# Stores of 128 partitions instead of 125 to a routed table

### Which function is being tuned?

```python
def reference(x, ...):
    h = _L0_tok_ref(x, L0_tok_weights)          # 7 taps: sum of x * tanh(conv); 250 tokens are left
    h = h + _L0_attn_ref(_layernorm(h), Wk, bk, Wq, bq, Wv, bv)
    h = h + _L0_ffn_ref(_layernorm(h), W1, b1, W2, b2, Wg, bg)
    return h

def _L0_ffn_ref(x, W1, b1, W2, b2, Wg, bg):
    xf = x.reshape(Bs * Ns, Ds)
    idx = jnp.argmax(xf @ Wg + bg, axis=-1)
    for e in range(num_experts):
        h = jax.nn.relu(xf @ W1[e] + b1[e])
        y = h @ W2[e] + b2[e]
        out = jnp.where((idx == e)[:, None], y, out)
    return out.reshape(Bs, Ns, Ds)
```

### Which lines change?

The indirect stores of a group take all 128 partitions of `rows` and `row_at` instead of the first 125. A bounds check at the last row of the table goes with them. Both tiles are filled once at the start, so that partitions 125 to 127 of `row_at` hold NOWHERE (1 << 20), which is above the bound: those three rows are skipped. The kernel goes on writing partitions 0 to 124 as before.

```diff
-        CONSTS = 21
+        CONSTS = 23
...
             pool.memset(padding_rows[:, TOKEN:ROW].bitcast(UINT32), NOWHERE).then_inc(padding_made, 1)
+            pool.memset(row_at[:, :, :], NOWHERE).then_inc(consts_made, 1)
+            pool.memset(rows[:, :, :, :], 0.0).then_inc(consts_made, 1)
             pool.memset(ones_bf[:, :], 1.0).then_inc(consts_made, 1)
...
                 for j in range(TILES):
                     pool.indirect_dma_start(
-                        out=routed, out_offset=bass.IndirectOffsetOnAxis(ap=row_at[0:HALF, g.of(2), j:j + 1], axis=0),
-                        in_=rows[0:HALF, g.of(2), j, :], in_offset=None).then_inc(routed_out[g.of(2)], 16)
+                        out=routed, out_offset=bass.IndirectOffsetOnAxis(ap=row_at[:, g.of(2), j:j + 1], axis=0),
+                        in_=rows[:, g.of(2), j, :], in_offset=None,
+                        bounds_check=PADDING + 127, oob_is_err=False).then_inc(routed_out[g.of(2)], 16)
```

### Where does the old version spend its time?

One profiled execution on the slowest core, in us unless ns is written; L12 is line 12 of the kernel. 1 busy time (PEld: TensorE's weight loads), 2 busy tenths in 40 slices (PEclk: granted clock), 3 DMA queues, 4 the chain that ended last, 5 costly groups with the idle time before them and its releaser, 6 DMA issues. The chain is left out here.

```text
span 413.8 us, 8428 instructions
## 1 busy us (share of the span) xinstructions
PE 354.6 (86%) x1921; PEld 250.9 (61%) x1922; DVE 283.6 (69%) x957; ACT 265.8 (64%) x727; POOL 285.1 (69%) x448
## 2 busy tenths in 40 slices
PE   7889988979979888897997998778868699999980
PEld 5355745646546565573664656557647498888870
DVE  1978887877966878786796687845663466666650
ACT  4567956857857677675785777638633466666640
POOL 2446348677694786866868478754788778888882
PEclk9999999999999999998998899959995989999996
DMA  7900001011110110110110001021132523333310
GB/s 202 331 25 29 0 27 51 18 36 26 34 45 13 38 36 22 45 26 25 29 30 18 15 11 26 14 68 26 44 82 66 139 79 91 84 96 88 100 45 0
DMA packets 31911, 22.53 MB, mean 54 GB/s; under 512 B 7315, under 2 KB 29526, under 8 KB 31760
## 3 DMA queue, kind: packets, MB, share of 16 engines
q1 hardware_dynamic: 24528, 13.90, 12.3%
q0 software_dynamic: 7360, 8.37, 7.1%
HBM read 13.29 MB, written 9.38 MB: 55 GB/s over the span
## 5 line engine op out<-in xcount | busy, mean ns | idle before, releaser
L1142 PE MATMUL conv_bank<-xT,tokw 128*128 128x500 f32 x224 | 113.2, 604 | 6.9 <-DVE prod L798 5.9
L541 POOL DMA_INDIRECT routed<-rows,row_at x64 | 77.4, 1209 | 23.6 <-issue 23.6
L798 DVE TENSOR_TENSOR prod<-conv_bank,xT 128x500 f32<-128x500 f32 x112 | 73.7, 669 | 19.9 <-ACT conv_bank L634 18.4
L580 POOL DMA_INDIRECT out_dram<-done_rows,token_at x70 | 70.0, 1000 | 12.9 <-issue 7.5
L634 ACT ACTIVATE conv_bank<-conv_bank 128x500 f32<-128x500 f32 x112 | 64.4, 576 | 13.5 <-PE conv_bank L1142 13.5
L526 POOL TENSOR_TENSOR prod<-prod 128x500 f32<-128x500 f32 x48 | 59.7, 1245 | 11.0 <-DVE prod L798 7.9
L1142 PEld LDWEIGHTS conv_bank<-xT,tokw 128*128 128x128 f32 x224 | 37.0, 192 | 29.0 <-issue 16.4
L642 ACT ACTIVATE m<-h_bank,norm 125x128 f32<-125x128 f32 x64 | 24.1, 456 | 23.7 <-POOL norm L511 23.7
L725 ACT ACTIVATE xs<-tl 128x128 f32<-128x128 f32 x70 | 33.9, 484 | 6.5 <-DMA tl<-routed 6.5
L1007 DVE TENSOR_TENSOR res<-tl,b_s 128x128 f32<-128x128 f32 x70 | 21.0, 300 | 23.1 <-PE conv_bank L1251 11.3
L660 ACT ACTIVATE qT<-q_bank,bq_s 128x500 f32<-128x500 f32 x16 | 10.9, 678 | 27.5 <-PE q_bank L1163 27.5
(11 more groups left out here) (207 smaller groups left out, 893.0 us busy)
## 6 DMA issues: line engine op xcount, KB each, us to landing
tl<-routed SPq DMA_DIRECT2D x70, 65.5 KB, 1.9
x_in<-in_x_dram SPq DMA_DIRECT2D x16, 256.0 KB, 2.8
out_dram<-done_rows,token_at POOLq DMA_INDIRECT x70, 2.3
w_s<-in_L_ffn_W_dram SPq DMA_DIRECT2D x1, 1024.0 KB, 5.6
w_s<-in_L_ffn_W_dram SPq DMA_DIRECT2D x2, 512.0 KB, 7.1
b_s<-in_L_ffn_b_dram SPq DMA_DIRECT2D x1, 1024.0 KB, 8.9
routed<-rows,row_at POOLq DMA_INDIRECT x64, 3.3
routed<-padding_rows SPq DMA_DIRECT2D x9, 65.5 KB, 2.8
```

Source lines behind the costliest of these rows:

```text
L541: pool.indirect_dma_start(out=routed, out_offset=bass.IndirectOffsetOnAxis(ap=row_at[0:HALF, g.of(2), j:j + 1], axis=0), in_=rows[0:HALF, ...
L580: pool.indirect_dma_start(out=out_rows, out_offset=bass.IndirectOffsetOnAxis(ap=token_at[:, j.of(RING):j.of(RING) + 1], axis=0), in_=done_ ...
L798: dve.tensor_tensor(prod[:, g.of(2), k].rearrange("p (b t) -> p b t", b=PER), w, xT[:, g.of(2), :, k:k + L], ALU.mult).then_inc(conv_mul, 1)
L1142: pe.matmul(conv_bank[n][:, 0:GT], tokw[:, k, :], xT[:, g.of(2), :, TAPS - 1:TX], start=True, stop=True).then_inc(conv_mm, 1)
```

### How long did it take before?

| | |
|---|---|
| time, median of 3 runs | 410.34 us (410.27 to 415.78) |
| span of the profiled execution | 413.8 us |
| mean granted TensorE clock | 0.945 |
| TensorE busy | 354.6 us (86%) |
| GpSimd busy | 285.1 us (69%) |
| VectorE busy | 283.6 us (69%) |
| ScalarE busy | 265.8 us (64%) |
| 64 stores to the table | 77.4 us on GpSimd, mean 1209 ns, first and last start 61.4 and 316.9 us; landing after 3.3 us (median) |
| one group's first store, and the next group's | start at 178.85 and 197.69 us; 0.30 us idle between the stores of a group |
| 70 stores to the output | 70.0 us on GpSimd, mean 1000 ns, first and last start 293.1 and 405.0 us; landing after 2.3 us (median) |

### Faster or slower?

New time over old: 0.9635, so faster.

The changed kernel takes 397.79 us (median of 4 runs, 396.76 to 399.92) beside 412.07 us for the kernel before (4 runs, 410.27 to 415.78): a ratio of 0.9635, 95% interval 0.9562 to 0.9708. The profiled executions span 413.8 us before and 398.1 us after, 15.7 us less; each is the longest of its four runs (415.78 and 399.92 us), so what follows takes apart 15.7 us and not the 14.3 us between the medians.

The account below looks back on a forecast made before the run. The prediction took a loop through GpSimd, holding four table stores, to set the 18.9 us group period. Saving 4 x 0.195 = 0.78 us over about 14 groups gave 10.9 us, likeliest 399.5 us, range 396 to 410.5.

Parts of the forecast that it names:

- the loop: Group stage: four table stores lie wholly in a loop through GpSimd that sets the group's period, some 6 us of it.
- The direction: Whole kernel: faster by over 2% (below 402.1 us), chance 0.62; within 2%, 0.35; slower by over 2%, 0.03.
- the price of a store: Table stores on GpSimd: 128 partitions wide, each takes 0.195 us less, 993 ns instead of 1188 ns.
- the earlier landing: Table stores landing earlier take most of VectorE's 1.21 us wait, but that wait is hidden before ScalarE's; counted as nothing.
- a comparison with the output stores: GpSimd's 128-partition output stores take 993 ns against 1188 ns to the table, and land in 2.3 us instead of 3.3.
- The term that was mis-sized: Table stores in the group stage: 4 x 0.195 = 0.78 us a group, over about 14 of 16 groups 10.9 us.

### Why the time fell: the stores were in the loop, and 125 was an awkward width

**What was forecast, and what held.** The prediction was 399.5 us, 10.9 us below the 410.34 us that the kernel before had shown by then; the kernel takes 397.79 us, 14.3 us below the 412.07 us measured before it. It said that the four table stores of a group lie in a loop through GpSimd (row numbers, four stores, the next group's normalization, then ScalarE, VectorE and TensorE to the next row numbers), and that each store would fall from 1188 to 993 ns. The direction and the loop held, and the price of a store nearly: the median store takes 974 ns.

**The main cause, shown.** The time fell because stores 128 partitions wide hold GpSimd for 974 ns each instead of 1188, and four of them stand in the loop: each group takes 0.89 us less at the same clock, 10.7 us over the twelve groups ahead of the first slots of part two. In the same twelve groups TensorE's half-speed stretches are gone, 5.4 us more. Two runs pin it to the width: with the bounds check alone and 125 partitions the kernel took 416.3 us where the kernel before took 415.0, and with 128 partitions, no check and every row written it took 398.3 us. Two more pin it to the place: with 0.95 us of small GpSimd operations put behind the short stores the kernel took 417.3 us, and with the same operations ahead of the wait for the row numbers it took 398.3 us. (The kernel before took 415.0 us beside all four.) In the first of these the stores still landed after 2.3 us instead of the 3.3 us of before, so the earlier landing gives nothing by itself, as forecast. VectorE did wait for that landing before (15.7 us in all), but it had to wait for ScalarE right behind it anyway.

**Why 125 is slow.** This was taken from a comparison with the output stores, without a reason. Stores of eight widths in one kernel gave it: 125 partitions took 1209 ns, 128 took 1005, 126 took 1015, 124 took 1344 and 127 took 2574. The length follows neither the number of rows nor the rows left over, but in the main the largest divisor up to 16 (where that is 16, it falls a little with the rows: 1005, 962 and 936 ns for 128, 112 and 96). The sizes of the DMA packets in the trace agree. Before, the table stores left 960 packets of 4,192 bytes (8 rows) and 320 of 524 bytes (1 row), which is 15 and 5 for each store: 125 rows as five shares of 25, each three eights and one. After, it is 960 of 4,192 bytes and 64 of 2,632: sixteen shares of 8, one of them with three skipped rows. In the Trainium skill, "DMA: Bandwidth & Descriptors", in the section "Why a DMA increments its semaphore by 16 and not by 1", the number of DMA engines that share a transfer is given in just this way: the ucode "picks the largest k ≤ 16 that divides both of those dim sizes". By that rule 128 goes to 16 engines, 125 to 5 and 127 to 1, and the order of all eight times agrees with it. The page adds that some direct copies issued by GpSimd are dealt out by sixteenths rounded up instead; the indirect stores here did not behave so (125 rows as sixteenths rounded up would be fifteen shares of 8 and one of 5, and no packet of 5 rows stands in the trace of before). What the trace does not show directly is on which engines the packets ran.

**The term that was mis-sized.** The prediction counted 4 x 0.195 = 0.78 us in about 14 groups, 10.9 us. Measured at full clock it is 0.89 us, since the idle time ahead of a group's first store fell too (0.62 to 0.55 us) and a store gained 0.21 to 0.24 us; and it was gained in twelve groups, 10.7 us. That 10.7 us lies so near 10.9 us is luck: the gain of a group was put too low and the number of groups too high. In the groups behind the twelve, where the slots of part two run beside, nothing was gained in sum: from there to the end the kernel took 150.5 us after and 149.4 us before. Why is open. With 128 partitions, every row written and no check the same stretch took 149.4 us, and with the additions ahead of the wait 147.6 us, so a difference of 1 us there is within what these traces spread.

**The term that was left out: TensorE's clock.** The prediction took a group as 18.9 us and had no term for the clock. That was one of three at a lower granted clock; the others took 16.0 or 17.2 us. In those three TensorE was granted half its clock (1.2 instead of 2.4 GHz) for a stretch. Lines of one of them, before the change: TensorE has waited 1.23 and 0.93 us, and two pairs of matmuls that take 1.1 us at full clock take 2.03 and 2.02 us.

```profile
223.44 0.65 PE L1156 MATMUL h_bank<-ident,m 125*128 125x125 f32 x4 [1.23 <-DVE hm L836]
...
225.01 2.03 PE L1142 MATMUL conv_bank<-xT,tokw 128*128 128x500 f32 x2 [0.93 <-DVE prod L798]
...
227.34 2.02 PE L1163 MATMUL q_bank<-mT,wq_s 128*128 128x500 f32 x2
```

The same place in the changed kernel:

```profile
210.48 0.65 PE L1159 MATMUL h_bank<-ident,m 125*128 125x125 f32 x4 [0.28 <-DVE hm L839]
...
212.06 1.11 PE L1145 MATMUL conv_bank<-xT,tokw 128*128 128x500 f32 x2 [0.94 <-DVE prod L801]
...
213.27 1.08 PE L1166 MATMUL q_bank<-mT,wq_s 128*128 128x500 f32 x2
```

The shorter loop takes 0.95 us from the first of the two waits, and in these twelve groups the clock did not fall once. That was worth 5.4 us on top (three groups of 18.87, 18.84 and 19.29 us that would have taken 17.2). The two waits alone do not decide it, though. In a long group of before that stayed at full clock (17.20 us) they are as long:

```profile
155.32 0.65 PE L1156 MATMUL h_bank<-ident,m 125*128 125x125 f32 x4 [1.21 <-DVE hm L836]
...
156.90 1.11 PE L1142 MATMUL conv_bank<-xT,tokw 128*128 128x500 f32 x2 [0.93 <-DVE prod L798]
```

What is shown is that the stretches go and come with the length of the loop: two or three of the twelve groups have one in each trace with the longer loop, none in the four traces of kernels that store 128 partitions to the table and have nothing put behind the stores. Why one long group has a stretch and the next has none stays open. The mean clocks of whole executions point the same way: 0.942 to 0.962 in fourteen runs of the kernel before, 0.960 to 0.974 in the four of the changed one. With the 0.95 us put back behind the stores such groups came back, and with half of it (the kernel took 409.6 us) they did as well, at 18.41, 18.22 and 17.85 us. Behind the twelfth group the clock gave nothing and took nothing: its mean is 0.89 before and after. So the parts are 10.7 + 5.4 us in the twelve groups, 0.8 us ahead of them, less 1.2 us behind: 15.7 us, the difference of the two profiled executions. The 0.8 us is no gain that can be put down to the change: the kernel with 128 partitions and every row written reached its first store at 61.38 us, as late as the kernel before at 61.35 us. So the forecast of 399.5 us came within 2 us of the time partly by luck: it lacked the clock's 5.4 us, and it started from a median of 410.34 us, which became 412.07 us with a fourth run and 415.0 us in fourteen later ones.

### What carries over to other kernels?

Look at the width of an indirect store as well as its size: in the widths tried here those with no large divisor up to 16 paid on GpSimd, and three padded partitions whose index lies above a bounds check were cheaper than the odd width (974 against 1188 ns a store). Before valuing a faster operation on an engine that is 69% busy, find the waits right behind it: here the four stores stood between a wait for the row numbers and an operation that three other engines waited for in turn, and 0.9 us there was worth 0.9 us a group, while the same work put ahead of the wait cost nothing. And compare several periods with their granted clock before one is taken as the period; here a loop 0.9 us shorter gave back clock as well, which no single group of before would have shown.

### What did the runs show of the hardware that was not expected?

A store of 127 partitions took 2574 ns on GpSimd against 1005 ns for 128 and 1015 ns for 126. Counting the rows of one share (127 for 127, 25 for 125, 9 for 126), the price is (2574 - 1209) / 102 = 13 ns a row between the first two and (1209 - 1015) / 16 = 12 ns between the last two, an estimate from these rows; 124, with shares of 31, stands above that line. Three skipped rows cost 12 ns a store at most (974 against 962 ns with all rows written and no check). Only 0.45 us of added time in a 15 to 16 us loop was enough to bring the half-speed stretches of TensorE back in three of twelve groups.
